# A four-layer graph network on one core: gathering tiles once into a ring of 16 groups, by a plan per step

### What does this kernel compute?

```python
edge_index = jnp.stack([src, dst])
# layer 0, twice (l = 0, 1): a mean per (dst, edge type), 65 types
seg = dst * 65 + edge_type
agg = segment_sum(h[src], seg).reshape(n, 65, 64)
cnt = segment_sum(ones, seg).reshape(n, 65, 1)
conv = relu(einsum('nrd,rdk->nk', agg / maximum(cnt, 1), W[l]) + h @ root[l] + bias[l])
h = conv + relu(h @ res_W[l] + res_b[l])
# layers 1 and 2 sum over row = src, looking at h[col]: cosine weights, attention weights
# layer 3, twice: h' = segment_sum(deg_inv_sqrt[src] * deg_inv_sqrt[dst] * h[src], dst)
out = ((h0 + h1 + h2) * 0.3) @ W.T + b
```

### What does the change do?

Each tile is gathered once, in groups of 8 into a ring of 16 groups (ND = 208 groups for 1662 tiles, 128 gathers in the body of the loop). The indices are loaded by DMA in batches of 8 groups, not copied by ScalarE. A plan, made once in `read_items`, has 18 numbers for each step: the region in PSUM of each of 8 items, its place in the ring, and the counts of finished gathers (of even and of odd groups) that TensorE waits for. GpSimd waits for `summed` in every kind of pass. In both typed passes the weights multiply the masks (128x1024) in place of the gathered rows (128x512). The ring lies over `h` in the typed passes and over `rec_b` and `tab` in the plain ones. The plain passes have a table of their own with rows of 64 numbers, not 68. The records of items shrink to two fields, local destination and type; those of tiles are the other two. An addition that rebuilt h after its split is gone. Cosine and attention passes stay as they were, but for the place of `msg`.

```diff
+RING = 16
+BATCH = RING // 2
+ND = -(-(NT + 1) // (G * RING)) * RING
...
+PLAN = 2 * G + 2
+def load_plan(nc, row, g):
+    _, values = nc.values_load_multi_w_load_instructions(
+        row[:, bass.ds(g * PLAN, PLAN)], engines=[ENG.PE], min_val=0, max_val=ND // 2 * 16 * G,
...
@@ edge_pass @@
-        if weighs:
-            msg = [sb(f"msg{s}", [P, G, aw]) for s in range(2)]
+        if weighs and dense is None:
+            msg = [home[:, s * G * aw:(s + 1) * G * aw].rearrange("p (j w) -> p j w", w=aw) for s in range(2)]
...
+                    def stage_index(s):
+                        if not s.first() and not (isinstance(s.g, int) and s.g == 1):
+                            for parity in range(2):
+                                sp.wait_ge(gathered[parity], s.half * (G * RING // 2 * 16) - (0 if s.slot else G * BATCH // 2 * 16))
+                        sp.dma_start(index[s.slot][:, :], dense[:, bass.ds(s.g * (BATCH * G), BATCH * G)]).then_inc(index_staged[s.slot], 16)
...
+                    def turn_of_ring(i):
+                        for k in range(RING):
+                            g, slot, half = i * RING + k, k % 2, i * (RING // 2) + k // 2
+                            if k % BATCH == 0:
+                                pool.wait_ge(index_staged[k // BATCH], (i + 1) * 16)
+                            if not isinstance(g, int) or g > 1:
+                                pool.wait_ge(gathered[slot], half * (16 * G))
+                                pool.wait_ge(summed, g - 1)
+                            pool.sem_inc(pool_turn, 1)
+                            for j in range(G):
+                                at, of = (k * G + j) * D, (k % BATCH) * G + j
+                                pool.indirect_dma_start(
+                                    ring[:, at:at + D], None, table,
+                                    bass.IndirectOffsetOnAxis(ap=index[k // BATCH][:, of:of + 1], axis=0),
+                                ).then_inc(gathered[slot], 16)
+                    turn_of_ring(0)
+                    with pool.Fori(1, ND // RING) as i:
+                        turn_of_ring(i)
...
                 def sum_up(s):
-                    regions = load_regions(nc, region_row, s.g, aw)
+                    if dense is not None:
+                        regions, where, even, odd = load_plan(nc, plan_row, s.g)
+                    else:
+                        regions = load_regions(nc, region_row, s.g, aw)
...
-                    elif kind == "plain":
-                        pe.wait_ge(gathered[s.slot], (s.half + 1) * (16 * G))
+                    if dense is not None:
+                        pe.wait_ge(gathered[0], even)
+                        pe.wait_ge(gathered[1], odd)
...
-                        elif kind == "plain":
-                            what = rows[s.slot][:, j, 0:aw]
+                        elif dense is not None:
+                            what = ring[:, bass.ds(where[j], D)]
...
+                    def weigh_mask(by):
+                        dve.tensor_tensor(mask[s.slot][:, :, :], mask[s.slot][:, :, :], by.unsqueeze(2).broadcast_to([P, G, P]),
+                                          ALU.mult).then_inc(weighed, 1)
...
-                        dve.tensor_scalar(field(3, s.g), weights[0], 1.0, None, ALU.mult).then_inc(weighed, 1)
-                        arrived(s)
-                        dve.tensor_tensor(m[:, :, :], r[:, :, 0:D], weights[0].unsqueeze(2).broadcast_to([P, G, D]),
-                                          ALU.mult).then_inc(weighed, 1)
+                        dve.tensor_scalar(field(TYPE, s.g), weights[0], 1.0, None, ALU.mult).then_inc(weighed, 1)
+                        weigh_mask(weights[0])
...
@@ read_items @@
+                with nc.allow_non_contiguous_dma(reason="one number of each tile, once"):
+                    sp.dma_start(item_dram.rearrange("a (q p) -> p (a q)", p=P), item[:, :]).then_inc(row_stored, 16)
+                for q in range(DC):
+                    sp.dma_start(tiles[:, q, :], rows[starts[q]:starts[q] + P, :]).then_inc(loaded[q], 16)
+                    if q == 1:
+                        sp.wait_ge(row_stored, 16)
+                        sp.dma_start(t["item_row"], item_dram).then_inc(row_loaded, 16)
...
+                of_step = plan.rearrange("p (g n) -> p g n", n=PLAN)
+                for n, of in ((0, t["item_block"]), (G, t["item_ring"])):
+                    dve.tensor_scalar(of_step[:, :, n:n + G], of.rearrange("p (g j) -> p g j", j=G), float(D), None,
+                                      ALU.mult).then_inc(k.sem, k.up())
+                for n, of in enumerate(last):
+                    dve.tensor_scalar(of_step[:, :, 2 * G + n], of, 1.0, float(16 * G), ALU.max, ALU.mult).then_inc(k.sem, k.up())
...
@@ gnn_kernel @@
-                        split.wait(dve)
-                        dve.tensor_tensor(h3, h3, h12[:, :, 0:D], ALU.add).then_inc(split.sem, split.up())
...
-        edge_pass(nc, "prop0", "plain", c, rec_a, 1, 2, acc, D, table=node_table, tw=WIDE, acc_row=row_a, region_row=tiles_a[64:65, :])
+        edge_pass(nc, "prop0", "plain", c, steps_a, 0, 0, acc, D, table=prop_table, tw=D, acc_row=row_a, region_row=tiles_a[64:65, :],
+                  dense=dense_a[:, 1, :], ring=b_and_tab, plan_row=plan_a)
```

More of the change, by code:

```diff
@@ L161, with within @@
 SPLIT = 512 - 4 * (D + 1)
+PLAN = 2 * G + 2
+def load_plan(nc, row, g):
+    _, values = nc.values_load_multi_w_load_instructions(
+        row[:, bass.ds(g * PLAN, PLAN)], engines=[ENG.PE], min_val=0, max_val=ND // 2 * 16 * G,
+        skip_runtime_bounds_check_because="the row holds regions, places in the ring and counts of gathers, by how it is made")
+    def within(value, high):
+        return nc.s_assert_within(value, 0, high, skip_runtime_bounds_check_because="it is so by how the row is made")
+    return ([within(v, (G - 1) * D) for v in values[0:G]], [within(v, (RING * G - 1) * D) for v in values[G:2 * G]],
+            values[2 * G], values[2 * G + 1])
 def load_regions(nc, row, g, aw):
@@ L175, in edge_pass @@
 def edge_pass(nc, name, kind, c, rec, f_index, f_local, acc, aw, table=None, tw=0,
-              own=None, ow=0, own_row=None, acc_row=None, region_row=None, beside=None, loads=None, clear_first=None):
+              own=None, ow=0, own_row=None, acc_row=None, region_row=None, beside=None, loads=None, clear_first=None,
+              dense=None, ring=None, plan_row=None, home=None):
     gathers = kind != "count"
@@ L204, in edge_pass @@
         zeros = sb("zeros", [P, 512], BF16)
-        if gathers:
+        if dense is not None:
+            index = [sb(f"index{s}", [P, BATCH * G], I32) for s in range(2)]
+            index_staged = [sem(f"index_staged{s}") for s in range(2)]
+        elif gathers:
             index = [sb(f"index{s}", [P, G], I32) for s in range(2)]
             rows = [sb(f"rows{s}", [P, G, tw]) for s in range(2)]
-        if weighs:
-            msg = [sb(f"msg{s}", [P, G, aw]) for s in range(2)]
+        if weighs and dense is None:
+            msg = [home[:, s * G * aw:(s + 1) * G * aw].rearrange("p (j w) -> p j w", w=aw) for s in range(2)]
         if looks:
@@ L243, in field @@
             return rec[:, bass.ds(g * G, G), f]
+        TYPE = 1
         def found_ap(w):
@@ L248, in edge_pass, with _ @@
         with nc.Block() as block:
-            if loads is not None:
+            if dense is not None:
                 @block.sync
                 def _(sp):
-                    loads(sp)
-            if gathers:
+                    def stage_index(s):
[3 more added lines that the diff above has]
+                        sp.dma_start(index[s.slot][:, :], dense[:, bass.ds(s.g * (BATCH * G), BATCH * G)]).then_inc(index_staged[s.slot], 16)
+                    stage_index(Step(0, 0, 0))
+                    stage_index(Step(1, 1, 0))
+                    if loads is not None:
+                        loads(sp)
+                    with sp.Fori(1, ND // RING) as i:
+                        stage_index(Step(i * 2, 0, i))
+                        stage_index(Step(i * 2 + 1, 1, i))
+                @block.gpsimd
+                def _(pool):
+                    def turn_of_ring(i):
[16 more added lines that the diff above has]
+                        turn_of_ring(i)
+            elif gathers:
                 @block.gpsimd
@@ L259, in step @@
                         pool.wait_ge(staged, s.g + 1)
[L261 to L264, removed]
+                        wait_positive(pool, weighed, (s.g - 1) * KW)
                         pool.sem_inc(pool_turn, 1)
@@ L292, in stage_weights @@
                     wait_positive(act, weighed, s.g - 1)
-                    nc.scalar.copy(weights[s.slot], field(3, s.g)).then_inc(placed, 1)
+                    nc.scalar.copy(weights[s.slot], field(TYPE, s.g)).then_inc(placed, 1)
                 def turn_out(s):
@@ L309, in step @@
```

(86 more changed lines are left out.)

49 lines of the change are left out of this document (34 added, 15 removed).

### What does the profiler show before the change?

One profiled execution on the slowest core, in us unless ns is written; L12 is line 12 of the kernel. 1 busy time (PEld: TensorE's weight loads), 2 busy tenths in 40 slices (PEclk: granted clock), 3 DMA queues, 4 the chain that ended last, 5 costly groups with the idle time before them and its releaser, 6 DMA issues. The chain is left out here.

```text
span 16972.7 us, 186006 instructions
## 1 busy us (share of the span) xinstructions
PE 10099.5 (60%) x47392; PEld 8563.1 (50%) x47393; DVE 6350.5 (37%) x8710; ACT 2066.5 (12%) x4427; POOL 11751.7 (69%) x12590
## 2 busy tenths in 40 slices
PE   6703488888692444438888858888834444344444
PEld 3302388888342333327777758888823333333333
DVE  8887844444201222234444442222231111211112
ACT  5500011111470000001111111111100000000000
POOL 2377777777677777757777747777657777677776
PEclk9855555555795555555555555555555555555555
DMA  8700011111692111121111131111321111211111
GB/s 268 280 2 10 4 26 26 26 26 26 195 333 47 26 26 26 26 33 27 27 27 27 27 26 27 27 27 27 26 29 28 28 28 28 33 28 28 28 28 31
DMA packets 788016, 855.01 MB, mean 50 GB/s; under 512 B 329788, under 2 KB 617212, under 8 KB 787708
## 3 DMA queue, kind: packets, MB, share of 16 engines
q0 software_dynamic: 392288, 368.31, 14.1%
q1 hardware_dynamic: 395676, 486.09, 8.8%
HBM read 395.97 MB, written 457.57 MB: 50 GB/s over the span
## 5 line engine op out<-in xcount | busy, mean ns | idle before, releaser
L267 POOL DMA_INDIRECT prop_rows<-node_table,prop_index x3520 | 3321.4, 944 | 1293.9 <-issue 1118.0
L267 POOL DMA_INDIRECT typed_rows<-typed_table,typed_index x3520 | 3321.6, 944 | 1155.2 <-issue 1123.6
L368 PE MATMUL prop_sums<-prop_rows,prop_mask 128*128 128x64 f32 x7040 | 1615.1, 425 | 2645.8 <-DMA prop_rows<-node_table,prop_index 2645.8
L368 PEld LDWEIGHTS prop_sums<-prop_rows,prop_mask 128*128 128x128 f32 x7040 | 1534.6, 331 | 2901.7 <-issue 2901.7
L368 PE MATMUL typed_sums<-typed_msg,typed_mask 128*128 128x64 f32 x7040 | 1550.8, 412 | 1586.6 <-DVE typed_msg L426 1322.7
L368 PEld LDWEIGHTS typed_sums<-typed_msg,typed_mask 128*128 128x128 f32 x7040 | 1472.3, 319 | 1861.6 <-issue 1861.6
L267 POOL DMA_INDIRECT attention_rows<-node_table,attention_index x1760 | 1660.5, 943 | 753.4 <-issue 599.7
L267 POOL DMA_INDIRECT cosine_rows<-node_table,cosine_index x1760 | 1660.6, 944 | 738.1 <-issue 531.5
L1271 POOL DMA_INDIRECT order_b<-move_b_what,move_b_at x1664 | 1632.0, 981 | 653.1 <-issue 565.0
L395 DVE TENSOR_TENSOR prop_mask<-rec_a,prop_held 128x1024 f32<-128x1024 f32 x440 | 537.3, 1221 | 3611.0 <-PE prop_sums L368 3611.0
L368 PE MATMUL attention_sums<-attention_msg,attention_mask 128*128 128x65 f32 x3520 | 807.6, 421 | 270.2 <-DVE attention_msg L466 270.2
(11 more groups left out here) (313 smaller groups left out, 14013.9 us busy)
## 6 DMA issues: line engine op xcount, KB each, us to landing
typed_table<-y_buf SPq DMA_DIRECT2D x442, 448.0 KB, 3.6
typed_table<-spare SPq DMA_DIRECT2D x440, 448.0 KB, 3.5
typed_rows<-typed_table,typed_index POOLq DMA_INDIRECT x3520, 2.4
prop_rows<-node_table,prop_index POOLq DMA_INDIRECT x3520, 2.5
cosine_rows<-node_table,cosine_index POOLq DMA_INDIRECT x1760
attention_rows<-node_table,attention_index POOLq DMA_INDIRECT x1760
order_b<-move_b_what,move_b_at POOLq DMA_INDIRECT x1664, 2.1
node_table<-tab SPq DMA_DIRECT2D x8, 1666.0 KB, 19.0
```

What stands on the lines that cost most here:

```text
L267: pool.indirect_dma_start(rows[s.slot][:, j, :], None, table, bass.IndirectOffsetOnAxis(ap=index[s.slot][:, j:j + 1], axis=0),).then_inc(g ...
L368: mm = pe.matmul(sums[s.slot][:, bass.ds(regions[j], aw)], mask[s.slot][:, j, :], what, start=False, stop=(j == G - 1), skip_group_check=True)
```

### How long did it take before?

| | before |
|---|---|
| median of 3 runs | 16995.65 us (16975.63 to 17000.83) |
| profiled execution, its own time | 16974.47 us |
| its span | 16972.7 us |
| GpSimd busy | 11751.7 us (69%), 12590 instructions |
| TensorE matmuls busy | 10099.5 us (60%), 47392 |
| VectorE busy | 6350.5 us (37%) |
| ScalarE busy | 2066.5 us (12%) |
| granted TensorE clock, mean | 0.557 of full speed |
| software-driven DMA queue | 392288 packets, 368.31 MB |

### What was predicted before the run?

The prediction took GpSimd's gathers to bound the four first-order passes, with TensorE and VectorE becoming the bound in the first typed pass. Its terms, -360 + 45 + 50 = -265 us from 16995.65, gave 16730 us, between 16610 and 16880.

### Did it help?

The edit saved 1.4% of the run time.

| | before | after |
|---|---|---|
| median of 4 runs | 16996.76 us (16975.63 to 17000.83) | 16759.68 us (16756.09 to 16763.90) |
| profiled execution, its span | 16972.7 us | 16757.7 us |
| ratio of the times | | 0.9863, 95% interval 0.9847 to 0.9878 |

The kernel became 1.37% faster by the ratio, 237 us by the medians; 16730 us was forecast, in a range of 16610 to 16880.

The account below looks back on a forecast made before the run.

Parts of the forecast that it names:

- Gathers bound three passes, 120 us gained in each: Both plain passes and the second typed one: GpSimd stays the bound, 208 groups replace 220, 120 us off each, 360 us gained.
- The first typed pass does not gain, since TensorE fills its step: First typed pass: TensorE works nearly the whole step, waiting only 0.8 us; TensorE and VectorE become the bound at about 10.25 us.
- It loses 45 us, by the longer product over the masks: First typed pass: product takes 1.21 us instead of 0.69, sums begin about 0.25 us later, pass takes about 2255 us.
- The load of the plan: TensorE's queue loads 18 numbers per step, not 8: within 20 us; slower case 1.5 us a step, 330 us, chance 0.06.
- Register offsets on every sum: First typed pass: with the 18-number load, they hold TensorE up, 1.5 us a step, about 17060 us; slower chance 0.06.
- Reading the items 30 us, a longer GpSimd loop 20 us: Reading items: 13 more loads, a store, some ten row passes, 30 us; longer GpSimd loop with fuller TensorE queue, 20 us.

### Why the sum of the prediction came near, and the steps that missed

The main cause of the outcome: each of the four passes over the first order gathers 1664 tiles and not 1760, and in three of them the GpSimd queue, 1.25 us a gather, sets the pace. With 104 spare gathers put back into each pass of the changed kernel, the second typed pass grew by 130 us and the two plain ones by 260 us, and the kernel took 17127.1 us instead of 16759.7. The three passes gained 353 us; 110 us of that were lost in the first typed pass, and 28 us outside the four. The loss in the first typed pass comes from the plan: one instruction loads its 18 numbers of 16 bits into TensorE's queue, takes 4.26 us (the 8 numbers of before took 0.77 us), and holds the next weight load up by 1.93 us a step.

**Gathers bound three passes, 120 us gained in each.** Right. The second typed pass became 112.8 us shorter and the plain ones 240.5 us together, 353 us against the 360 forecast.

**The first typed pass does not gain, since TensorE fills its step.** Right in mechanism. Even with the late zeros mended it took 2182.5 us (with 10 numbers of 16 bits loaded and item j always summed into region j) or 2192.0 us (with the same 18 numbers brought by two loads), near the 2205.2 of before and not the 2093 of the second typed pass. In the change as made, 104 more gathers lengthened it not at all.

**It loses 45 us, by the longer product over the masks.** This step failed, in its size and in its reason. The pass lost 110 us, and the product made none of it. The product over the masks put alone into the kernel before cost 3 us in this pass and nothing in the whole (ratio 1.0001). It did lengthen the ordinary step, by 0.17 us on average; but before the change 15 steps had waited 1.7 us each for a pause in the gathers, and the longer steps took these pauses in. The forecast reckoned with one length for all steps and so missed this.

**The load of the plan: part of 20 us of small terms, and, at 1.5 us a step, the way in which the time could end slower.** The term was mis-sized in the sum. With the same numbers brought by two loads (8 of 32 bits in 0.77 us, 10 of 16 bits in 2.57 us) the pass was 123 us shorter and the kernel took 16635.5 us. The load is 3.5 us longer than before, but the first 2.4 us of it pass while TensorE works off what is queued, and part of the rest lies under the product: the sums begin 0.75 us behind the product that should release them, and the step grew by 0.5 us, which over 220 steps is the 110 us. The price of 1.5 us a step was three times too high.

**"Register offsets on every sum" as part of that way.** Wrong. With all 18 numbers loaded and the regions fixed, so that half of the arithmetic is gone, the gap stayed at 1.93 us and the kernel at 16753.9 us.

**Reading the items 30 us, a longer GpSimd loop 20 us.** The first addition of the counting pass moved from 1482.4 to 1499.8 us, so the reading and what comes ahead of it cost 17 us; all that lies outside the four passes, 28 us. The longer loop body cost nothing to be seen: in the plain passes the GpSimd queue has a gap of 2.1 us every 141.6 us before and after.

The terms as measured: -353 + 110 + 28 = -215 us, the difference of the two spans. The forecast of -265 us was 50 us too good: 65 us too little loss in the first typed pass and 7 us too much gain in the others, against 22 us too much (50 for 28) elsewhere. That it came so near is in part luck. The 45 us for the product stood where nothing was lost by the product, and the load, put into a term of 20 us, cost 123 us; the two errors have opposite signs.

What stays open: why a number of 16 bits takes longer to load than one of 32. In the first typed pass, going from 8 to 18 numbers of 32 bits made the load 1.01 us longer (0.10 us a number), and going from 10 to 18 of 16 bits 1.87 us (0.23 us a number). But the two kinds stood in different rows of SBUF and in different kernels, and no run has the 18 numbers of the plan in 32 bits.

The Trainium skill's page "Perfetto Trace Analysis", section "Sequencer Loop", says that the sequencer reads the next instruction, pushes it into a queue if it is one for the engine, and starts executing it in microcode if it is a control instruction. The trace agrees, if the load counts as a control instruction: in the step from 3007 us the weight loads already queued run on for 2.4 us of the load, and the next weight load starts 0.15 us after its end.

### What carries over to other kernels?

- Ask of each stage which engine fills its step before crediting it with a saving. Fewer gathers gave 113 to 121 us in passes bound by gathers and none in the one where TensorE's step was as long as the gathers'.
- Numbers that an engine's queue loads into registers are on that engine's path where its step has no slack. If a weight load waits for "issue" at the same place in each step, look up the source line of the load of numbers above it in the profile: its duration, less the work that the engine still has queued, is about the gap. Here loads of 0.77, 1.77 and 2.40 us were hidden behind 2.2 to 2.4 us of queued work, and one of 4.26 us was not; two loads in place of one made the pass 123 us shorter.
- A longer instruction on a chain costs its length only where the chain ends last in every step. The product over twice the elements, 0.5 us longer, cost 3 us over 220 steps, since it no longer waits for the gathers and the longer steps take in the pauses of the gathers. A forecast needs the spread of the steps and not only their mean.

### What did the runs show of the hardware that was not expected?

**One load of many 16-bit numbers.** In the first typed pass TensorE's queue took 4.26 us to load 18 numbers of 16 bits, 2.40 to 2.57 us for 10 of 16 bits, 1.77 us for 18 of 32 bits and 0.77 us for 8 of 32 bits (medians). The load of 18 of 16 bits leaves 1.93 us of gap ahead of the next weight load in this pass; the plain passes have a gap of about 2.2 us there too, but they wait for the gathers and lose nothing by it. 18 of 32 bits in the kernel before: no gap in either.

**TensorE's clock moves within a pass.** The same 16 matmuls take 3.67 or 2.0 us. In the kernel before, three stretches with sums of neighbouring steps (window and length in us, busy times by engine, granted clock, DMA share, GB/s):

```profile
3043.80:3047.40 3.60, 3.59 (x17) 3.60 (x18) 0.54 (x1) 0.00 (x0) 2.69 (x4) 0.50 0.16 27
3053.70:3055.70 2.00, 1.95 (x16) 1.86 (x16) 0.55 (x1) 0.00 (x0) 1.39 (x3) 1.00 0.10 17
3063.80:3067.40 3.60, 3.60 (x17) 3.60 (x18) 0.52 (x1) 0.00 (x0) 2.69 (x4) 0.50 0.14 26
```

A granted clock of 0.50 is the level of 1.2 GHz, 1.00 that of 2.4 GHz. Ahead of the faster stretch TensorE had waited 0.93 us for the product, and ahead of the two slower ones 0.76 and 2.19 us, so these rows don't tell why the clock rose there. But a step bound by TensorE has no single length: with the masks weighed in the kernel before, steps of 10.0 to 10.3 us stand beside one of 8.7 us at the higher level.

**A gap in the GpSimd queue.** In all gathering passes before and after, one gather in 112 starts about 1.8 us late, waiting for "issue". Before, with 16 gathers in the loop's body, and after, with 128:

```profile
12558.39 0.95 POOL L267 DMA_INDIRECT prop_rows<-node_table,prop_index  x1 [2.08 <-issue]
12700.05 0.94 POOL L267 DMA_INDIRECT prop_rows<-node_table,prop_index  x1 [2.15 <-issue]
```

```profile
12579.90 0.94 POOL L307 DMA_INDIRECT rec_b_and_tab<-prop_table,prop_index  x1 [2.10 <-issue]
12721.51 0.94 POOL L307 DMA_INDIRECT rec_b_and_tab<-prop_table,prop_index  x1 [2.12 <-issue]
```

The distance is 141.6 us in both, 112 gathers. It goes by gathers and not by time: in the first typed pass after, whose steps are longer, the same 112 gathers make it 148 us. And with 8 spare gathers put back into each turn, 136 in the loop's body, it is 136 gathers and 171.6 us. So the length of the loop can matter; what makes the gap stays open.

The busy time of a gather, 0.94 us, isn't its transfer: it lands 2.4 us after issue (median, part 6 of the page). The Trainium skill's page "Perfetto Trace Analysis", section "Summary: the profiler window per engine type", says that for DMAs issued by GpSimd the profile leaves out the movement of the data; these numbers agree.
